# State-space loop of a Perceiver layer: chunk distances moved into the norms' round trips, and group sums on VectorE ahead of the mean and variance matmuls

### What is the reference?

```python
xz = x @ W_in                                   # 512 -> 2 x 1024
xe, z = jnp.split(xz, 2, axis=-1)
...                                             # causal convolution of 4 taps, silu, projections to dt, B, C
def step(state, inp):
    x_t, dt_t, dec_t, B_t, C_t = inp
    state = state * dec_t[..., None] + (dt_t * x_t)[..., None] * B_t[:, None, None, :]
    y_t = jnp.einsum('bhdn,bn->bhd', state, C_t)
    return (state, y_t)
_, ys = jax.lax.scan(step, state0, xs)
y = y + xh * D_skip[None, None, :, None]
y = y.reshape(b, L, D_INNER) * silu(z)
mu = y.mean(-1, keepdims=True)
var = ((y - mu) ** 2).mean(-1, keepdims=True)
y = (y - mu) * jax.lax.rsqrt(var + LN_EPS) * ln_g + ln_b
return y @ W_out
```

### Which lines change?

Four things. In tiles 2 to 5 VectorE adds the eight channel groups of y to two before the mean, and the eight of the squares to two before the variance (a 512-wide and a 256-wide add each, in room of `st`, which is free then); TensorE then does two matmuls where it did eight. Distances 1 to 4 of the next tile are spread over the round trips of mean, variance and reciprocal root, and distance 5 is done there too, in the step before its own. The next input's statistics, and GpSimd's root for them, come before distances 6 and 7 where they came behind 5 to 7. The last tile's distances 6 and 7 are done one step sooner, in tile 6's.

```diff
--- before.py
+++ after.py
@@ -835,6 +835,8 @@
     hT = [sb(f"hT{q}", [P, PT]) for q in range(2)]
 
     sq = vT[:].rearrange("p (m t) -> p m t", m=MC)
+    SUMMED = range(2, NT - 2)
+    ysum, sqsum = st[:, 0:2, 0:P], st[:, 4:6, 0:P]
     xfp = [xfp[0], sb("xfp1", [P, KD, PT]), xfp[1]]
 
     def xfT_tile(t):
@@ -905,9 +907,11 @@
     s_sT = sem("B_sT")
     s_y2 = sem("B_y2")
     s_y = sem("B_y")
+    s_ysum = sem("B_ysum")
     s_mean = sem("B_mean")
     s_yc = sem("B_yc")
     s_sq = sem("B_sq")
+    s_sqsum = sem("B_sqsum")
     s_vcol = sem("B_vcol")
     s_out = sem("B_out")
     s_xf = sem("B_xf")
@@ -1051,10 +1055,10 @@
             chunk_products(t, q, range(FIRST_PAIRS, Q))
 
         def step(t, q, more, more2):
+            if more2:
+                rsqrt(0, t + 2)
             if t > 0:
                 last_products(t, q)
-            if more2:
-                rsqrt(0, t + 2)
             if more:
                 pairs(t + 1)
 
@@ -1231,9 +1235,13 @@
         def mean(t, q):
 
             pe.wait_ge(s_y, t + 1)
-            for m in range(MC):
-                mm = nc.tensor.matmul(ps[:, B_OUT, 0:P], c["ones_over_c"][:], y[q][:, m, :], start=(m == 0),
-                                      stop=(m == MC - 1))
+            of = y[q]
+            if t in SUMMED:
+                pe.wait_ge(s_ysum, 2 * SUMMED.index(t) + 2)
+                of = ysum
+            for m in range(of.shape[1]):
+                mm = nc.tensor.matmul(ps[:, B_OUT, 0:P], c["ones_over_c"][:], of[:, m, :], start=(m == 0),
+                                      stop=(m == of.shape[1] - 1))
             mm.then_inc(s_mean, 1)
 
         def output(t, q):
@@ -1247,9 +1255,13 @@
 
                 pe.wait_ge(s_pr, 6 * t + 18)
             pe.wait_ge(s_sq, t + 1)
-            for m in range(MC):
-                mm = nc.tensor.matmul(ps[:, B_VAR, 0:1], sq[:, m, :], c["ones_over_c"][:, 0:1], start=(m == 0),
-                                      stop=(m == MC - 1))
+            of = sq
+            if t in SUMMED:
+                pe.wait_ge(s_sqsum, 2 * SUMMED.index(t) + 2)
+                of = sqsum
+            for m in range(of.shape[1]):
+                mm = nc.tensor.matmul(ps[:, B_VAR, 0:1], of[:, m, :], c["ones_over_c"][:, 0:1], start=(m == 0),
+                                      stop=(m == of.shape[1] - 1))
             mm.then_inc(s_vcol, 1)
 
         def ffn_input_transposed(t):
@@ -1607,7 +1619,7 @@
             nc.vector.tensor_tensor(v[0][:], dts[:], xc[q][:], ALU.mult).then_inc(s_v, 1)
 
 
-        def inside_chunks(t, q, distances):
+        def inside_chunks(t, q, distances, parts=("moved", "summed")):
             def weight(j):
 
                 return cbw[:, j, :].rearrange("p (k t) -> p k t", t=Q).unsqueeze(1)[:, :, :, j:Q].to_broadcast(
@@ -1624,19 +1636,21 @@
                     chain(t, nc.vector.tensor_tensor(four(y[q], 0), four(v[0], 0), weight(0), ALU.mult))
                     dve.wait_ge(s_dec, 8 * t + 8)
                     continue
-                new, old = v[j % 2], v[(j - 1) % 2]
-                if j >= 2:
-
-                    dve.wait_ge(s_vend, 8 * t + j - 1)
-                nc.vector.tensor_tensor(chunks(new)[:, :, j:Q], chunks(dec)[:, :, j:Q],
-                                        chunks(old)[:, :, j - 1:Q - 1], ALU.mult).then_inc(s_v, 1)
-                dve.wait_ge(s_v, 8 * t + j + 1)
-                if t == 0:
-
-                    dve.wait_ge(a.s_f1_mm, NT)
-                chain(t, nc.vector.tensor_tensor(four(tmp, j), four(new, j), weight(j), ALU.mult))
-                chain(t, nc.vector.tensor_tensor(chunks(y[q])[:, :, j:Q], chunks(y[q])[:, :, j:Q],
-                                                 chunks(tmp)[:, :, j:Q], ALU.add))
+                if "moved" in parts:
+                    new, old = v[j % 2], v[(j - 1) % 2]
+                    if j >= 2:
+
+                        dve.wait_ge(s_vend, 8 * t + j - 1)
+                    nc.vector.tensor_tensor(chunks(new)[:, :, j:Q], chunks(dec)[:, :, j:Q],
+                                            chunks(old)[:, :, j - 1:Q - 1], ALU.mult).then_inc(s_v, 1)
+                if "summed" in parts:
+                    dve.wait_ge(s_v, 8 * t + j + 1)
+                    if t == 0:
+
+                        dve.wait_ge(a.s_f1_mm, NT)
+                    chain(t, nc.vector.tensor_tensor(four(tmp, j), four(v[j % 2], j), weight(j), ALU.mult))
+                    chain(t, nc.vector.tensor_tensor(chunks(y[q])[:, :, j:Q], chunks(y[q])[:, :, j:Q],
+                                                     chunks(tmp)[:, :, j:Q], ALU.add))
 
         def skip(t, q):
             chain(t, *[nc.vector.scalar_tensor_tensor(y[q][:, m, :], xc[q][:, m, :], chan[:, m, 6:7], y[q][:, m, :],
@@ -1666,6 +1680,20 @@
             back(t, nc.vector.tensor_tensor(flat(v[1]), flat(prod[q]), banks(0, 2), ALU.mult))
             back(t, nc.vector.tensor_tensor(y[q][:], y[q][:], v[1][:], ALU.add))
             nc.vector.tensor_tensor(y[q][:], y[q][:], zs[q][:], ALU.mult).then_inc(s_y, 1)
+            if t in SUMMED:
+                dve.wait_ge(s_y, t + 1)
+                groups_summed(t, st[:, 0:4, 0:P], y[q], s_ysum)
+
+        def groups_summed(t, room, of, s_sum):
+            n = 2 * SUMMED.index(t)
+            nc.vector.tensor_tensor(room, of[:, 0:4, :], of[:, 4:8, :], ALU.add).then_inc(s_sum, 1)
+            dve.wait_ge(s_sum, n + 1)
+            nc.vector.tensor_tensor(room[:, 0:2, :], room[:, 0:2, :], room[:, 2:4, :], ALU.add).then_inc(s_sum, 1)
+
+        def squares_summed(t):
+            if t in SUMMED:
+                dve.wait_ge(s_sq, t + 1)
+                groups_summed(t, st[:, 4:8, 0:P], sq, s_sqsum)
 
         def centred(t, q):
             dve.wait_ge(s_mean, t + 1)
@@ -1673,9 +1701,11 @@
             nc.vector.tensor_tensor(y[q][:], y[q][:], ps[:, B_OUT, 0:P].unsqueeze(1).to_broadcast([P, MC, P]),
                                     ALU.subtract).then_inc(s_yc, 1)
 
-        def output(t):
+        def variance(t):
             dve.wait_ge(s_vcol, t + 1)
             nc.vector.tensor_copy(mv[1][:, 1:2], ps[:, B_VAR, 0:1]).then_inc(s_var[1], 1)
+
+        def output(t):
             dve.wait_ge(s_rstd[1], t + 1)
             dve.wait_ge(s_out, t + 1)
             back(t, nc.vector.scalar_tensor_tensor(xres[:, t, :], ps[:, B_OUT, :], rstd[1][:], xres[:, t, :],
@@ -1683,6 +1713,7 @@
             assert done["back"] == OWN_B, done
             statistics(2, t)
 
+        def ffn_input(t):
             if t > 0:
                 dve.wait_ge(s_xf_d, 16 * t)
             normalise(2, xf, t, s_xf)
@@ -1715,18 +1746,19 @@
             nc.vector.tensor_scalar(a_neg[:], a_neg[:], -1.0, None, ALU.mult).then_inc(s_aneg, 1)
 
         def chunks_finished(t, q):
-            done["chain"] = 2 * FIRST_PAIRS - 1
             inside_chunks(t, q, range(FIRST_PAIRS, Q))
             skip(t, q)
 
         def step(t, q, more, more2):
-            if t > 0:
-                chunks_finished(t, q)
             if more2:
                 statistics(0, t + 2)
-            offset_added(t)
+            if 0 < t < NT - 1:
+                inside_chunks(t, q, range(FIRST_PAIRS + 1, Q))
+            if t > 0:
+                skip(t, q)
             if more2:
                 normalise(0, xms[t + 2], t + 2, s_xm)
+            offset_added(t)
             if more:
                 softplus(t + 1)
             shared(t, 0)
@@ -1744,11 +1776,24 @@
                 states_wanted(t + 1)
                 inside_chunks(t + 1, 1 - q, [0])
             shared(t, 3)
+            if more:
+                inside_chunks(t + 1, 1 - q, [1])
             centred(t, q)
             if more:
-                inside_chunks(t + 1, 1 - q, range(1, FIRST_PAIRS))
+                inside_chunks(t + 1, 1 - q, [2])
+            squares_summed(t)
+            if more:
+                inside_chunks(t + 1, 1 - q, range(3, FIRST_PAIRS))
             shared(t, 4)
+            variance(t)
+            if more:
+                inside_chunks(t + 1, 1 - q, [FIRST_PAIRS], ["moved"])
             output(t)
+            if more:
+                inside_chunks(t + 1, 1 - q, [FIRST_PAIRS], ["summed"])
+            ffn_input(t)
+            if more and not more2:
+                inside_chunks(t + 1, 1 - q, range(FIRST_PAIRS + 1, Q))
             shared(t, 5)
 
         def last():
```

### What did one profiled run look like?

One profiled execution on the slowest core, in us unless ns is written; L12 is line 12 of the kernel. 1 busy time (PEld: TensorE's weight loads), 2 busy tenths in 40 slices (PEclk: granted clock), 3 DMA queues, 4 the chain that ended last, 5 costly groups with the idle time before them and its releaser, 6 DMA issues. The chain is left out here.

```text
span 1515.8 us, 21042 instructions
## 1 busy us (share of the span) xinstructions
PE 1433.6 (95%) x8208; PEld 1075.9 (71%) x8208; DVE 707.8 (47%) x1454; ACT 384.4 (25%) x812; POOL 278.3 (18%) x379
## 2 busy tenths in 40 slices
PE   8899999997888999999989889999999999999998
PEld 4556666675776778777767668577877878878776
DVE  0245444549888877767776434611212112121124
ACT  1111122255455344344432111001111111111110
POOL 2011111214253242515223102230000000000003
PEclk9999999998698999999999999999999999999999
DMA  9633228300100122121232239646767677576635
GB/s 369 263 137 112 112 111 308 123 1 1 43 8 8 36 70 63 57 77 50 63 126 70 84 104 391 216 173 220 275 213 289 231 259 289 196 293 246 242 131 161
DMA packets 129889, 235.75 MB, mean 156 GB/s; under 512 B 8203, under 2 KB 40971, under 8 KB 125206
## 3 DMA queue, kind: packets, MB, share of 16 engines
q1 hardware_dynamic: 121846, 214.21, 39.5%
q0 software_dynamic: 4864, 15.21, 2.9%
q10 hardware_dynamic: 3104, 5.31, 0.9%
HBM read 217.34 MB, written 18.94 MB: 156 GB/s over the span
## 5 line engine op out<-in xcount | busy, mean ns | idle before, releaser
L2275 PEld LDWEIGHTS psC<-C_hTs,C_w 128*128 128x128 f32 x1536 | 209.3, 190 | 6.7 <-issue 6.7
L2275 PE MATMUL psC<-C_hTs,C_w 128*128 128x160 f32 x1536 | 212.1, 300 | 0.0
L2481 DVE TENSOR_TENSOR C_hTs<-C_sl,psC 128x160 f32<-128x160 f32 x128 | 41.1, 321 | 208.7 <-ACT C_sl L2351 208.7
L1094 PE MATMUL psAB<-arena,w_in_a 128*128 128x128 f32 x768 | 111.4, 283 | 6.1 <-ACT arena L1366 6.1
L2283 PE MATMUL psC<-C_w,C_hTs 128*128 128x512 f32 x256 | 114.1, 598 | 0.9 <-DVE C_hTs L2481 0.8
L1094 PEld LDWEIGHTS psAB<-arena,w_in_a 128*128 128x128 f32 x768 | 100.2, 198 | 9.6 <-ACT arena L1451 5.3
L2351 ACT ACTIVATE C_sl<-psC 128x160 f32<-128x160 f32 x128 | 38.8, 303 | 266.1 <-PE psC L2275 194.0
L2204 POOL DMA_INDIRECT C_gathered<-expert_rows,C_slot_i x16 | 16.7, 1046 | 477.5 <-DMA expert_rows<-C_gathered 472.9
L341 PEld LDWEIGHTS psAB<-arena 128*128 128x128 f32 x768 | 88.1, 192 | 14.1 <-issue 7.1
L341 PE MATMUL psAB<-arena 128*128 128x128 f32 x768 | 92.6, 278 | 2.1 <-ACT arena L522 1.5
L2283 PEld LDWEIGHTS psC<-C_w,C_hTs 128*128 128x128 f32 x256 | 47.3, 190 | 55.6 <-issue 54.6
(11 more groups left out here) (281 smaller groups left out, 2373.5 us busy)
## 6 DMA issues: line engine op xcount, KB each, us to landing
C_w<-in_ew SPq DMA_DIRECT2D x48, 1024.0 KB, 9.3
C_w<-in_ew SPq DMA_DIRECT2D x16, 2048.0 KB, 10.8
arena<-in_sw SPq DMA_DIRECT2D x96, 256.0 KB, 3.4
arena<-in_ctxT SPq DMA_DIRECT2D x16, 1024.0 KB, 7.0
arena<-in_ctx SPq DMA_DIRECT2D x16, 1024.0 KB, 6.8
w_in_a<-in_ew SPq DMA_DIRECT2D x16, 1024.0 KB, 7.1
C_w<-in_sw SPq DMA_DIRECT2D x8, 1024.0 KB, 16.2
C_w<-in_sw SPq DMA_DIRECT2D x3, 2048.0 KB, 13.6
```

Of the source, the lines that this page charges most:

```text
L1094: mm = nc.tensor.matmul(ps[:, banks[j], a * P:(a + 1) * P], w_in[k][:, m * P:(m + 1) * P], xmT[:, k, :], start=(k == 0), stop=(k == KD - 1))
L2275: mm = nc.tensor.matmul(ps[:, 2 + m % 3, a * CAP:(a + 1) * CAP], w_of(q, a, k, m), xsT[q][:, k, :], start=(k == 0), stop=(k == KD - 1))
L2481: nc.vector.tensor_tensor(eT[q][:, m, :], sl[m % 2][:, 0:CAP], ps[:, 2 + m % 3, CAP:2 * CAP], ALU.mult).then_inc(s_e, 1)
```

### How long did it take before?

| What | Before |
|---|---|
| Time, median of 3 | 1516.64 us |
| The profiled execution: own time, span | 1517.56 us, 1515.8 us |
| Mean granted TensorE clock | 0.976 of 2.4 GHz |
| Busy over the span: TensorE, VectorE, ScalarE, GpSimd | 95%, 47%, 25%, 18% |
| 400 to 500 us (tiles 0 and 1), busy: TensorE, VectorE | 84.1, 85.1 us |
| 820 to 840 us (tile 6 to tile 7), busy: TensorE, VectorE | 14.7, 14.3 us |

### What did the forecast say?

The prediction took TensorE as the limit in tiles 2 to 6 and VectorE as setting the pace in tiles 0 and 1. Its terms, 11 + 6 + 4 = 21 us off 1516.6, gave 1496 us, range 1488 to 1508.

### What happened to the run time?

The kernel now needs 0.69% less time.

The changed kernel takes 1506.65 us (median of 4 runs, 1504.02 to 1508.84) against 1516.56 us before; the ratio is 0.9931, 95% interval 0.9919 to 0.9942. It is about 10 us faster, inside the predicted range but with less than half of the forecast gain of 21 us. The profiled execution has a span of 1505.7 us (1515.8 before).

The account below looks back on a forecast made before the run.

Parts of the forecast that it names:

- 11 us from 48 removed matmuls in tiles 2 to 5: Tiles 2 to 5: dropping six of eight mean and variance matmuls saves 3.35 us a tile, 13.4 us, counted as 11.
- nothing for VectorE's new adds: Tiles 2 to 5: VectorE's adds take 2.2 us a tile, fit its over 5 us free in 20, so cost nothing.
- 6 us from filled waits in tiles 0 and 1: Tiles 0 and 1: VectorE's waits at mean, root, variance and input norm filled with distances; 6 of some 10 us counted.
- 4 us at the last tile: Last tile: its distances come before the shared product's wait, so TensorE's 4.0 us wait for GpSimd goes; 4 us counted.
- All of it is on TensorE's path; I count 11 us: Tiles 2 to 5: the 13.4 us of removed matmuls all shorten TensorE's path, less small waits, leaving 11 us.
- strongest contrary case: Tiles 2 to 5: TensorE's path runs through VectorE, adds and delays outweigh removed matmuls; about 1520 us, slower 0.03.

### Why was the prediction right in sign and range, and twice too large?

The forecast was 1496 us (1488 to 1508), of four terms: 11 us from 48 removed matmuls in tiles 2 to 5, nothing for VectorE's new adds, 6 us from filled waits in tiles 0 and 1, 4 us at the last tile. Measured: 1506.65 us against 1516.56, ratio 0.9931 (0.9919 to 0.9942). That the time fell inside the range is in part luck: the largest term brought 1.2 us in place of 11, and 2.0 us came from tile 2's input norm, which was in no term.

**The main cause of what was measured:** the time fell through the new order of VectorE's work (and of GpSimd's root, which goes with it), not through the removed matmuls. With the order alone, all matmuls kept, the kernel took 1507.27 us against 1517.29 on the same chip, ratio 0.9926.

**The step that failed** is "All of it is on TensorE's path; I count 11 us". A full TensorE was taken for a TensorE that nothing else could stop; 2.4 us were allowed for small waits, and the waits took nearly all. Tiles 2 to 5 got 1.2 us shorter by the sums (282.49 to 281.26 us). In each tile the mean shed 1.34 us (1.95 to 0.61), and TensorE then waited 1.11 us, ahead of the projection of the next input to dt, B and C, for ScalarE's silu of that input. The variance shed 1.34 us (1.84 to 0.50), and TensorE then waited 0.86 us for the product that VectorE makes for the shared experts' second matmul (the shared product). Neither wait was to be seen before, since the matmuls lay over them. With ScalarE's silu moved ahead of a copy that it stood behind (that of the pair weights, the products of C and B inside a chunk) the kernel took 1502.32 us. With ScalarE's squares moved ahead of the time steps' magnitudes as well it took 1496.66 us (ratio 0.9858). This is the time that had been forecast, by another sum: tiles 2 to 5 were 12.4 us shorter than before, the part behind the loop 3 us longer. The same swap of the silu without the sums gave nothing (1507.10 against 1507.27 us), so it pays only where the sums have uncovered the wait. The evidence was in the trace of before, in ScalarE's timeline of tile 4:

```profile
674.12 1.01 ACT L1429 COPY arena<-psAB 128x1024 f32<-128x1024 f32 x1 [4.58 <-PE psAB L1168]
675.15 1.28 ACT L1387 ACT_TABLE_LOAD   x1
676.45 1.06 ACT L1387 ACTIVATE arena<-arena 128x1024 f32<-128x1024 f32 x1
```

ScalarE sat idle for 4.58 us ahead of the pair weights' copy, with the silu (L1387) behind it. The silu ended at 677.51 us, and the projection on TensorE started at 677.62.

**The size of the removed work** was 2.68 us a tile, not 3.35, and all of it came back when both waits were gone (tile 4 took 73.99 us without sums and 71.29 with them). The forecast multiplied six matmuls by the mean length of one record, 0.313 and 0.245 us. But a matmul leaves two records here (128 for 64 matmuls), and they overlap: the sixteen of a mean take 1.95 us together, though one of them lasts 0.275. The mean's 0.313 is also too high for tiles 2 to 5, because it holds tiles 0 and 1, where the sixteen took 3.65 and 3.78 us, at a granted clock of 0.54 and 0.50.

**VectorE's adds cost nothing by their length**, as forecast: they took 8.9 us, and with the ScalarE order mended tiles 2 to 5 gained all of the matmuls' time with the adds in place. The price was in their place. The squares' adds came 2.45 us before the squares were there, and held up the shared product behind them. With the sums alone in the old order, the adds behind distance 4, the kernel was 6 us faster than before (ratio 0.9960) and each of tiles 2 to 5 took 1.35 us less, against 0.3 for sums and new order together in tiles 3 to 5. The forecast's strongest contrary case, that TensorE's path runs through VectorE, was thus half right, by order and not by load.

**Tiles 0 and 1:** 6 us forecast, 3.7 measured (plus 0.4 from before them). Some 0.6 of the 3.7 goes with a higher TensorE clock ahead of tile 0's mean in that execution: the kernel with the order alone gained 3.2 us here, and three others with the same order 3.0 to 3.2. The wait for the mean went, but VectorE then waited 3.5 us for the variance and 2.2 us for GpSimd: filled waits came back in part at the next round trip. From 400 to 500 us VectorE's waits fell from 11.3 to 8.2 us in sum, 3.1 us where 6 were counted.

**Tile 2:** not in the sum, and 2.0 us shorter with the change. In the kernel before TensorE waited 2.0 us there for the next input's norm; with statistics and root ahead of distances 6 and 7 that wait is gone, and without the sums the tile is still 1.67 us shorter.

**The last tile:** 4 us forecast, 4.4 measured over tiles 6 and 7, of which 2.9 is the wait of TensorE for GpSimd at the last tile (4.0 to 1.1 us). The reason given was that all of the last tile's distances now come before VectorE's next wait for a shared product. Distances 6 and 7 are the smaller part of it: with these two put back into their own step the wait was 1.5 us, so at least 2.5 of the 2.9 us come from distance 5 in the step before or from the earlier root, which no run separates. Of the rest, 0.6 us is a wait for the shared product at the end of tile 6 that went (at 826.33 us before), and what is left moves with TensorE's clock (below).

**Behind the loop** 1.35 us were lost, with a wait of 1.1 us of TensorE for the first gathered expert rows that the trace of before does not show. That wait stands in the trace of every kernel with the group sums (0.8 to 1.2 us) and in none without them. What delays the rows was not tried.

### What carries over to other kernels?

When an engine is full, the work removed from it pays only as far as its next input is early: before counting removed time, look at each place where the engine would arrive sooner, and at how long ago what it needs next was made. If another engine made it just in time while it sat idle ahead of an instruction of another chain, move that first. An added operation in an in-order queue is priced by when its input arrives, not by its length.

### What did the runs show of the hardware?

TensorE's granted clock differs between executions where the instructions are the same or nearly so, and that costs or gives 0.6 to 2 us. From 384 to 390 us, before tile 0, it was 0.85 in the changed kernel and 0.50 in the one without group sums, with the same instructions up to there: the first six records of the input matmuls took 0.91 us in the one and 1.62 in the other, and VectorE waited 0.50 us for TensorE in the other alone, 16 us later. Around the last tile it was 0.61 in the change at 825 to 830 us, after some 2 us of short waits, and 0.71 in the next five; with the last tile's distances 6 and 7 put back into its own step it stayed at 1.00 through 820 to 855 us after waits of much the same length, and tile 7 took 55.28 us against 57.63. Below 1.00 such a stretch is a mix of the levels of 2.4 and 1.2 GHz: eight transposes took 1.94 us there and 1.06 us at full clock. With the sums alone tile 6, which they do not touch, was 1.7 us shorter than before. It ended at 828.60 us with the clock at 1.00 up to there; before, the clock had fallen within the tile (0.67 at 825 to 830 us), where four records of shared-expert matmuls took 3.47 us in place of 1.98.

VectorE's operations with two inputs in SBUF last longer while GpSimd works, and so do GpSimd's. Tile 5's eight skip operations took 2.19 us before (from 707.50 us) and 2.98 us after, where GpSimd's four products of C and B for the pairs inside a chunk (700.96 to 702.75 us) now fall upon them. Tile 4's three operations of the softplus went from 1.47, 1.43 and 1.31 to 1.23, 1.22 and 1.23 us when GpSimd's four products moved away, and the four products themselves from 3.74 us beside the softplus to 1.79 us beside the skip operations:

```profile
700.71 2.98 DVE L1656 SCALAR_TENSOR_TENSOR arena<-arena 128x128 f32<-128x128 f32 x8
```

```profile
700.96 1.79 POOL L1020 TENSOR_TENSOR arena<-arena 128x128 f32<-128x128 f32 x4
```

The Trainium skill, "SBUF — State Buffer", section "Who interferes with whom", states that a VectorE instruction with two SBUF inputs contends with a GpSimd instruction that reads SBUF; the trace agrees, with the durations above.

ScalarE's table load ahead of the silu took 1.28 us (668.73 us in the changed kernel's timeline), and was more than half of the 2.34 us that table load and silu put between copy and projection. The Trainium skill, "ScalarE: Activation LUTs", section "What ACT_TABLE_LOAD costs", gives 1283 ns for the load, which agrees, and another 1380 ns of drain, which these rows do not show: the silu began 0.01 us after the load's end.
